# Statistics of two tiles in one interleaved operation, and a new mixing of the experts' matrix products

## The diff under test

There are four parts. (1) The statistics of two tiles are taken by one operation that reads their elements alternately, so that its results for even and odd elements are those of the two tiles; the aggregation is gone, and the sum of squares is divided by 128 in GpSimd's step that adds epsilon. (2) A maximum with zero (`held`) becomes a reduction over pairs of a number and a stored zero. (3) The registers' range is no longer checked when the experts' numbers (TensorE) and the row starts (the DMA queue's engine) are loaded. (4) The lists of steps and their lags are new on TensorE, VectorE, ScalarE and GpSimd; on TensorE the first products of chunks 1 to 3 now stand singly between second products.

```diff
+def stats_of_pair(out, pair):
+    return dve.bn_stats(out, x_all[:, pair, 0:F].rearrange("p q f -> p f q"))
 def stats_of(n):
     dve.wait_ge(s_x[n], 16)
-    for q in range(Q):
-        last = dve.bn_stats(stats[n % 2][:, q, :], x_all[:, n * Q + q, 0:F])
-    last.then_inc(s_bn, 1)
-    dve.wait_ge(s_bn, n + 1)
-    for q in range(Q):
-        last = dve.bn_aggr(mv[:, n * Q + q, :], stats[n % 2][:, q, :])
+    for q in range(n * Q, (n + 1) * Q, 2):
+        last = stats_of_pair(mv[:, q:q + 2, :], slice(q, q + 2))
     last.then_inc(s_mv, 1)
...
 def stats_of2(G):                       # the second layer norm, likewise
...
-pool.tensor_scalar(veps[:, c], mv[:, c, 1], EPS, None, ALU.add)
+pool.tensor_scalar(veps[:, c], mv[:, c, 2], 1.0 / F, EPS, ALU.mult, ALU.add)
...
-dve.tensor_scalar(held[G.p][:], shifted[G.p][:, 1], 0.0, None, ALU.max).then_inc(s_args, 1)
+dve.tensor_reduce(held[G.p][:], or_zero[G.p][:], AX.X, ALU.max).then_inc(s_args, 1)
...
 def values_of(eng, table, G, largest):
     return nc.values_load_multi_w_load_instructions(
-        table[0:1, bass.ds(G.n * Q, Q)], engines=[eng.engine], min_val=0, max_val=largest)[1]
+        table[0:1, bass.ds(G.n * Q, Q)], engines=[eng.engine], min_val=0, max_val=largest,
+        skip_runtime_bounds_check_because="the table is made on the chip and capped there")[1]
...
 run_steps(pe, [      # TensorE, the entries of the expert stage alone, in their order
-    load_experts, expert(0, 0), expert(0, 1), expert(0, 2), expert(0, 3), expert(1, 0), hidden(3, 0),
-    expert(1, 1), hidden(3, 1), expert(1, 2), transposes4, expert(1, 3), expert(2, 0), hidden(3, 2),
-    expert(2, 1), expert(2, 2), expert(2, 3), expert(3, 0), expert(3, 1), expert(3, 2), expert(3, 3),
-    hidden(0, 0), hidden(1, 0), hidden(1, 1), hidden(1, 2), hidden(0, 1), hidden(0, 2),
-    hidden(2, 0), hidden(2, 1), hidden(2, 2)
+    load_experts, hidden(1, 2), expert(0, 0), expert(0, 1), expert(0, 2), hidden(3, 0), expert(0, 3),
+    hidden(2, 0), expert(1, 0), expert(1, 1), hidden(3, 1), expert(1, 2), hidden(3, 2), expert(1, 3),
+    transposes4, expert(2, 0), expert(2, 1), hidden(2, 1), expert(2, 2), expert(2, 3), hidden(2, 2),
+    expert(3, 0), expert(3, 1), expert(3, 2), hidden(0, 0), expert(3, 3), hidden(0, 1), hidden(0, 2),
+    hidden(1, 0), hidden(1, 1)
...
```

More of the change, by code:

```diff
@@ L69 @@
 ROW = F + 4
+WEIGHT, MEAN, RSTD, TOKEN = F, F + 1, F + 2, F + 3
 STEEP = 2.0 ** 100
@@ L181, in build @@
         H_sb = [sb(f"H{i}", [P, KC, GT]) for i in range(2)]
-        stats2 = [sb(f"p2_stats{i}", [P, Q, 6]) for i in range(2)]
         veps2 = [sb(f"p2_veps{i}", [P, Q]) for i in range(2)]
@@ L224, in build @@
         ahead = sb("ahead", [1, E])
-        stats = [sb1(f"stats{i}", [P, Q, 6]) for i in range(2)]
-        mv = sb1("mv", [P, TILES, 2])
+        mv = sb1("mv", [P, TILES, 3])
         veps = sb1("veps", [P, TILES])
@@ L247, in build @@
         shift = sb1("shift", [P, TILES])
-        shifted = [sb1(f"shifted{i}", [P, 2, Q, H]) for i in range(2)]
+        shifted = [sb1(f"shifted{i}", [P, Q, H]) for i in range(2)]
+        or_zero = [sb1(f"or_zero{i}", [P, Q, H, 2]) for i in range(2)]
         held = [sb1(f"held{i}", [P, Q, H]) for i in range(2)]
@@ L280, in build @@
         s_bd = sem("bd_cleared")
+        s_zero = sem("zeros_beside_e")
         s_gw = sem("gate_weights_cleared")
@@ L286, in build @@
         s_wa = sem("wa_ready")
-        s_bn = sem("stats_of_tiles")
         s_mv = sem("mean_var_ready")
@@ L328, in build @@
         s2_const = sem("p2_constants")
-        s2_bn = sem("p2_stats_of_tiles")
         s2_mv = sem("p2_mean_var_ready")
@@ L455, in _ @@
                 pool.memset(minus1[:], -1.0).then_inc(s_const, 1)
+                for i in range(2):
+                    pool.memset(or_zero[i][:], 0.0).then_inc(s_zero, 1)
                 pool.wait_ge(s_const, 1)
@@ L464, in rstd_of @@
                     pool.wait_ge(s_mv, end)
-                    pool.tensor_scalar(veps[:, c], mv[:, c, 1], EPS, None, ALU.add).then_inc(s_veps, 1)
-                    pool.tensor_tensor(mneg[:, c], mv[:, c, 0], minus1[:, c], ALU.mult).then_inc(s_mneg, 1)
+                    pool.tensor_scalar(veps[:, c], mv[:, c, 2], 1.0 / F, EPS, ALU.mult, ALU.add).then_inc(s_veps, 1)
+                    pool.tensor_tensor(mneg[:, c], mv[:, c, 1], minus1[:, c], ALU.mult).then_inc(s_mneg, 1)
                     pool.wait_ge(s_veps, batch + 1)
@@ L516, in _ @@
                           allow_small_or_imprecise_dtypes=True).then_inc(s2_const, 1)
-                pool.iota(x_all[:, :, ROW - 1], pattern=[[P, TILES]], base=0, channel_multiplier=1,
+                pool.iota(x_all[:, :, TOKEN], pattern=[[P, TILES]], base=0, channel_multiplier=1,
                           allow_small_or_imprecise_dtypes=True).then_inc(s2_const, 1)
                 pool.wait_ge(s2_const, 6)
-                pool.memset(nobody[:, ROW - 1:ROW], float(NOBODY)).then_inc(s2_const, 1)
+                pool.memset(nobody[:, TOKEN:TOKEN + 1], float(NOBODY)).then_inc(s2_const, 1)
                 pool.affine_select(out=before[:], in_=ones16[:], compare_op=ALU.is_gt, fill=0.0, base=0,
@@ L529, in rstd_of2 @@
                 def rstd_of2(G):
-                    var = x_all[:, bass.ds(G.n * Q, Q), F + 1]
+                    var = x_all[:, bass.ds(G.n * Q, Q), RSTD]
                     wait_apart(pool, s2_mv, G.n + 1, s_passed)
-                    pool.tensor_scalar(veps2[G.p][:], var, EPS, None, ALU.add).then_inc(s2_veps, 1)
+                    pool.tensor_scalar(veps2[G.p][:], var, 1.0 / F, EPS, ALU.mult, ALU.add).then_inc(s2_veps, 1)
                     pool.wait_ge(s2_veps, G.n + 1)
@@ L553, in _ @@
                 run_steps(pool, [
-                    (SEAM + 8, put), (5, h_out), (2, rstd_batches), Experts(EXPERTS + 7, scatter), (3, V_low(1)),
-                    (SEAM - 5, rstd_of2), (5, x_plus_relu), (2, V_low(0))])
+                    (SEAM - 4, rstd_of2), (SEAM + 9, put), (3, V_low(1)), (2, rstd_batches), (6, x_plus_relu),
+                    (4, h_out), (2, V_low(0)), Experts(EXPERTS + 9, scatter)])
                 for i in range(NB4):
@@ L594, in exps @@
                         act.wait_ge(s_num, Q // 2 * (G.n - 1))
-                    act.activation(V[G.p][:, :, :, 0, D], shifted[G.p][:, 0], ACT.Exp, bias=scale_ln[:])
-                    act.activation(V[G.p][:, :, :, 1, D], shifted[G.p][:, 0], ACT.Exp, bias=scale_ln[:], scale=0.2)
+                    act.activation(V[G.p][:, :, :, 0, D], shifted[G.p][:], ACT.Exp, bias=scale_ln[:])
+                    act.activation(V[G.p][:, :, :, 1, D], shifted[G.p][:], ACT.Exp, bias=scale_ln[:], scale=0.2)
                     act.activation(ex_held[G.p][:], held[G.p][:], ACT.Exp, scale=-0.8).then_inc(s_ex, 1)
@@ L639, in normalise2 @@
                         last = act.activation(xn2[G.p][:, q, :], x_all[:, G.n * Q + q, 0:F], ACT.Identity,
-                                              scale=x_all[:, G.n * Q + q, F + 1:F + 2], bias=shift2[G.p][:, q:q + 1])
+                                              scale=x_all[:, G.n * Q + q, RSTD:RSTD + 1], bias=shift2[G.p][:, q:q + 1])
                     last.then_inc(s2_xn, 1)
@@ L707, in _ @@
                 run_steps(act, [
[L708 to L714, removed]
+                    (1, normalise), Experts(EXPERTS + 9, H_high(3)), Experts(EXPERTS + 9, gelu4(2)),
+                    (2, steep_head(0)), (SEAM + 5, gelu((0, 1))), Experts(EXPERTS + 9, H_high(2)),
+                    Experts(EXPERTS + 8, gelu4(0)), (2, exps), Experts(EXPERTS + 8, H_high(0)),
+                    Experts(EXPERTS + 8, gelu4(1)), (SEAM + 7, tanh), Experts(EXPERTS + 8, H_high(1)),
+                    Experts(EXPERTS + 8, gelu4(3)), (SEAM + 2, normalise2), Experts(EXPERTS + 7, high_part4),
+                    (1, split_weights), (1, xT_out), (SEAM + 5, logits_out), (2, steep_head(1)), (6, exp_h),
+                    (2, steep_head(2)), (2, V_high), (SEAM + 4, gelu((2, 3))), (SEAM + 2, high_part)])
             @block.tensor
@@ L941, in _ @@
                 run_steps(pe, [
[L942 to L957, removed]
@@ L958, in _ @@
-                    (5, sum_tiles((2, 3))), Experts(EXPERTS + 3, hidden(2, 1)), (3, guard_back),
-                    Experts(EXPERTS + 3, hidden(2, 2)), (SEAM + 4, logits_back)], *LOOP1)
+                    Experts(EXPERTS + 7, load_experts), Experts(EXPERTS + 6, hidden(1, 2)),
+                    Experts(EXPERTS + 7, expert(0, 0)), Experts(EXPERTS + 7, expert(0, 1)),
+                    Experts(EXPERTS + 7, expert(0, 2)), Experts(EXPERTS + 6, hidden(3, 0)),
+                    Experts(EXPERTS + 7, expert(0, 3)), (SEAM + 3, transposes2), (3, project),
@@ new lines, in _ @@
+                    Experts(EXPERTS + 6, hidden(2, 0)), (3, ei_head(3)), Experts(EXPERTS + 7, expert(1, 0)),
+                    (SEAM + 6, logits_back), (3, guard_rows), Experts(EXPERTS + 7, expert(1, 1)),
```

(61 more changed lines are left out.)

## The computation

```python
# x: (32, 256, 128), adj: (256, 256)
x = x + gnn(layernorm(x), adj, W, a)      # 4 heads of 32; graph attention, then elu
x = x + ffn(layernorm(x), W1, b1, Wg, bg, Wd, bd)

def layernorm(x):
    m, v = x.mean(-1, keepdims=True), x.var(-1, keepdims=True)
    return (x - m) / sqrt(v + 1e-5)

def ffn(x):                                # 8192 tokens
    H = gelu(x @ W1 + b1)                  # 128 -> 512
    probs = softmax(H @ Wg + bg)           # 8 experts
    assign = argmax(probs)
    for e in range(8):                     # 512 -> 128, for the tokens that chose e
        out += where(assign == e, probs[:, e] * (H @ Wd[e] + bd[e]), 0)
```

## The kernel as it stood

| | |
|---|---|
| median of three runs | 443.42 us |
| the profiled execution | 442.87 us, span 440.9 us |
| TensorE matmul busy | 368.6 us (84%) |
| VectorE busy | 342.3 us (78%) |
| ScalarE busy | 324.3 us (74%) |
| GpSimd busy | 259.6 us (59%) |

### One profiled run, no edit

One profiled execution on the slowest core, in us unless ns is written; L12 is line 12 of the kernel. 1 busy time (PEld: TensorE's weight loads), 2 busy tenths in 40 slices (PEclk: granted clock), 3 DMA queues, 4 the chain that ended last, 5 costly groups with the idle time before them and its releaser, 6 DMA issues. The chain is left out here.

```text
span 440.9 us, 11883 instructions
## 1 busy us (share of the span) xinstructions
PE 368.6 (84%) x3470; PEld 242.7 (55%) x3471; DVE 342.3 (78%) x1210; ACT 324.3 (74%) x701; POOL 259.6 (59%) x279
## 2 busy tenths in 40 slices
PE   0888899889899877697999998589869999999950
PEld 0455566656566554443555553356557676767750
DVE  4769999999999999685868868579558787878620
ACT  2397899989898978699999996177547767677710
POOL 4325356476776666577877777655615555555652
PEclk9999999999999999898999999589969999999985
DMA  7950000000000000000111111422322222222100
GB/s 193 305 150 1 1 3 2 1 0 0 1 0 1 4 0 1 2 0 11 43 43 54 49 57 50 112 62 75 93 63 80 72 77 67 73 65 71 49 30 0
DMA packets 27730, 21.61 MB, mean 49 GB/s; under 512 B 5520, under 2 KB 24469, under 8 KB 27684
## 3 DMA queue, kind: packets, MB, share of 16 engines
q1 hardware_dynamic: 22112, 12.36, 11.4%
q0 software_dynamic: 4352, 8.53, 5.7%
q10 hardware_dynamic: 1220, 0.16, 0.3%
HBM read 11.91 MB, written 9.65 MB: 49 GB/s over the span
## 5 line engine op out<-in xcount | busy, mean ns | idle before, releaser
L548 POOL DMA_INDIRECT out<-yo,idx_out x72 | 71.1, 987 | 63.7 <-DVE yo L1318 46.5
L627 ACT ACTIVATE steep<-psum,eh 128x256 bf16<-128x256 f32 x192 | 75.1, 491 | 13.4 <-DVE C L1053 13.1
L541 POOL DMA_INDIRECT lists<-x_all,place x64 | 64.7, 1011 | 25.3 <-issue 25.3
L773 PE MATMUL psum<-xTs,Wa1rep 128*128 128x512 f32 x128 | 68.3, 638 | 0.9 <-ACT steep L627 0.9
L487 POOL TENSOR_TENSOR Vlo<-V,Vhi 128x528 f16<-128x528 f32 x32 | 42.1, 1318 | 43.7 <-ACT Vhi L604 43.7
L933 PE MATMUL psum<-Wd_lo,H_hi 128*128 x288 | 63.5, 228 | 4.1 <-issue 3.8
L935 PE MATMUL psum<-Wd_hi,H_lo 128*128 x288 | 61.9, 223 | 0.0
L934 PE MATMUL psum<-Wd_hi,H_hi 128*128 x288 | 61.8, 222 | 0.0
L695 ACT ACTIVATE psum<-psum,b_sb 128x512 f32<-128x512 f32 x72 | 46.4, 662 | 17.6 <-PE psum L905 17.4
L1306 DVE TENSOR_TENSOR H_lo<-psum,H_hi 128x512 f16<-128x512 f32 x72 | 47.7, 680 | 1.6 <-ACT H_hi L704 1.6
L704 ACT ACTIVATE H_hi<-psum 128x512 f16<-128x512 f32 x72 | 42.8, 596 | 1.9
(11 more groups left out here) (171 smaller groups left out, 998.5 us busy)
## 6 DMA issues: line engine op xcount, KB each, us to landing
xg<-lists SPq DMA_DIRECT2D x72, 66.0 KB, 1.9
x_all<-in_x SPq DMA_DIRECT2D x16, 256.0 KB, 5.4
out<-yo,idx_out POOLq DMA_INDIRECT x72, 2.3
lists<-x_all,place POOLq DMA_INDIRECT x64, 2.4
lists<-nobody SPq DMA_DIRECT2D x9, 66.0 KB, 7.2
adj_i<-in_adj SPq DMA_DIRECT2D x1, 256.0 KB, 5.8
W_sb<-in_L_ffn_W SPq DMA_DIRECT2D x1, 256.0 KB
a_sb<-in_L_gnn_a ACTq DMA_DIRECT2D x1, 128.0 KB, 4.4
```

The costliest lines, as they stand in the source:

```text
L541: pool.indirect_dma_start(out=lists[:, :], out_offset=bass.IndirectOffsetOnAxis(ap=place[G.p][:, q:q + 1], axis=0), in_=x_all[:, G.n * Q + ...
L548: pool.indirect_dma_start(out=out[:, :], out_offset=bass.IndirectOffsetOnAxis(ap=idx_out[G.p][:, q:q + 1], axis=0), in_=yo[G.p][:, q, :], ...
L627: last = act.activation(steep[h % 2][:, b, jt, :], ei_ps[h][:, b * N:(b + 1) * N], ACT.Relu, bias=eh[G.p][:, 2, JT * b + jt, h:h + 1], sca ...
L773: pe.matmul(ei_ps[h][:], Wa1rep[:, h, :], xTs[G.p][:], start=True, stop=True).then_inc(s_ei[h], 1)
```

## Expected

VectorE was taken to bound the attention stage and TensorE, fed by its sequencer, the expert stage. 443.4 - 11 - 9 gave about 423 us; 2 us kept for new waits made it 425 us, range 414 to 437 us.

## Measured

Change in run time: -5.6%.

The kernel after took 417.48 us, the median of four runs (415.88 to 418.34), beside 442.34 us before (the three runs given for it above and a fourth). The ratio is 0.9439, with a 95% interval of 0.9382 to 0.9495: 25 us or 5.6% faster. The profiled execution took 418.34 us, with a span of 416.4 us.

What follows compares the result with a forecast made beforehand.

Steps and rivals of the forecast that it cites:

- The attention stage: Attention stage: VectorE, busy 91%, is the bound, so cheaper statistics and reduction return time; 11 us counted on the path.
- the prediction's own split: Statistics sets save some 8 us each: first nearly whole in the attention stage, second about half; reduction perhaps 2 us.
- The expert stage: Expert stage: TensorE is fed by its sequencer; mixing and unchecked load save 0.5 us for each of 18 groups, 9 us.
- The mixing: Expert stage, TensorE: first products of 0.22 us between second ones let the sequencer run ahead; within the 0.5 us a group.
- The 2 us kept for the reordered engines: Whole kernel: 2 us added to the forecast for new waits between the reordered engines.
- The other side: TensorE waits for late hidden chunks, 1 us in each of 18 groups, more at seams; near 447 us; slower by over 1% 0.04.

## Afterwards

### Why the prediction came true, and where its steps missed

The forecast was 425 us, with a range of 414 to 437 us; the kernel took 417.48. It became faster as was said, but by 25 us, where 18 were forecast: the expert stage gave 4.5 us more than was counted, and 2 us kept back for new waits were not needed.

**The main cause.** Of the 25 us, about 15 come from the range check that TensorE's queue no longer makes when it loads the numbers of four experts, once in each of 18 groups. With this check alone taken out on TensorE the kernel took 428.09 us, 14.5 us less than before, and with it taken out on the DMA queue as well 426.42 us, 16.0 us less; the spacing of groups fell from 7.25 to 6.32 and 6.29 us. The check held the sequencer for 1.1 us a group, and the matmuls behind it, which need register work of their own, found no lead left. The other 10 us come from the cheaper statistics and the reduction.

**The attention stage: right in its mechanism, with some luck in the size.** The prediction took VectorE for the bound and counted 11 us from cheaper statistics and the reduction, priced from a 420 ns operation on 256 elements. With these alone the kernel took 431.97 us, 10.4 us less, and the expert stage began 10.8 us earlier. The paired operation measured 408 to 412 ns, both sets together 23.4 us where 23 were forecast, and the reduction saved the 2 us. But by the prediction's own split (8 us of the first set, half of the second's 8, and 2 for the reduction) the attention stage should have gained 14 us; that 11 of them count was not argued.

**The expert stage: the mechanism right, the term too small.** The prediction said that TensorE's sequencer starves the array, and counted 0.5 us a group, 9 us in all, for the mixing of first and second products and the unchecked load together. It was 0.86 us a group in the steady part, and 13.5 us over the stage (146.2 us after, 159.7 before). The 0.5 us was read from one gap of 0.53 us behind a run of first products. That was one of the longer ones: there the next matmul came 0.69 us later than back to back, and over eight groups 0.36 us on average. What was named but not counted is what follows the gap. The sequencer takes 0.24 us for three second products and the array 0.165 us, so without a lead the next 16 took 1.49 us on average in place of 0.89. The two losses make 0.96 us a group, and the check taken out on TensorE alone gave back 0.93. The term that was mis-sized is this one: 0.6 us a group for the matmuls behind the gap was missing.

**The mixing: wrong.** First products placed singly between second ones were named as one of the two ways in which the sequencer gets ahead. With the old order and both checks gone, groups were 6.29 us apart, and 6.28 us with the cheaper statistics as well: a little less than the 6.39 us of the new order. The old order put nine first products, 9 x 0.216 = 1.9 us of array time, over the load. Mixing helps only against the same list with clumps (6.39 and 6.61 us).

**The 2 us kept for the reordered engines: about nothing, but made of a loss and its cure.** With the new lists alone the kernel took 451.67 us, 9.3 us more, 7.6 us of it ahead of the expert stage. With statistics, reduction and unchecked loads but the old lists it took 418.37 us, within the intervals of 417.48. So the lists cost the kernel measurable time only where the old operations and the check were still there. The reduction seems to be part of that cure: in the new lists six of 16 maxima with zero were held up behind GpSimd (8.8 us for all), and the reduction in their place took 3.0 us. But only 2.7 of the 7.6 us had gathered by the end of the attention stage, and what the rest is made of was not taken apart.

**The other side** was said to be TensorE waiting for a late hidden chunk, which would have made the kernel slower, 447 us. No wait of that kind shows in the steady part after: from 318 to 400 us, all of TensorE's waits for another engine add up to under 1 us:

```profile
PE psum L935 <- DVE yo L1319: 0.4, 1, 0.4
PE psum L935 <- DVE H_lo L1307: 0.3, 1, 0.3
PE psum L893 <- DVE xn L1294: 0.2, 1, 0.2
```

### What to carry to other kernels

Where an engine looks busy but its short instructions start further apart than the array needs (0.08 us here where 0.055 us do), look at its queue for register work, loads and checks: they show under the sequencer's name, and they are to be timed from the start of one to the start of the next, not by their durations. Ask of a reordering and a cheaper operation which brings the gain by undoing each alone: here 16.0 and 10.4 us came from two local edits, and four new lists could be put back at no measurable cost.

### What the runs showed of the hardware that was not expected

- A range check of one register takes 0.3 us of TensorE's sequencer, though its instructions are recorded as 0.146 and 0.018 us; four of them held it for 1.1 us. The Trainium skill (Advanced Engine Details and Errata, Sequencer Loop) says that other engine instructions can be read and queued while a control instruction executes. By that alone the check could be hidden. Here it was not, as the matmuls behind it wait for register work that stands behind the check in the same queue: it cost 0.93 us a group on TensorE, and the measurement decides.
- A maximum by `tensor_scalar` in VectorE's queue (128x16) lasted 0.17 us in most of its executions and 1.16 us when it started up to 0.13 us after a `tensor_tensor` of GpSimd on 512 or 528 elements, ending with it. The reduction in its place had a mean of 0.186 us in all its 16 executions, in the same lists, though 14 of them started while a `tensor_tensor` of GpSimd ran. The Trainium skill (SBUF — State Buffer, Who interferes with whom) says that `tensor_scalar` can enter a mode that takes the port pair shared with GpSimd, and that the later of the two is blocked until the other ends, while a `tensor_reduce` never contends on this chip. The trace agrees on both for these operations. It does not for a `tensor_tensor` of GpSimd that raises 8 elements to a power in 2.93 us: a maximum that started 0.34 us after it lasted 0.17 us.
- Reading two tiles alternately, with a stride of a whole row of 132 numbers between neighbours, shows no cost: 408 ns for 256 elements, beside 420 ns for a reduction over 256. The same statistics over 256 contiguous numbers were not run.
